# A two-layer Perceiver block on one core: how the rows of the two mixtures of experts travel, and the order of layer 1's context products

**Trace summary.** One profiled execution on the slowest core, in us unless ns is written; L12 is line 12 of the kernel. 1 busy time (PEld: TensorE's weight loads), 2 busy tenths in 40 slices (PEclk: granted clock), 3 DMA queues, 4 the chain that ended last, 5 costly groups with the idle time before them and its releaser, 6 DMA issues. The chain is left out here.

```text
span 2088.3 us, 39146 instructions
## 1 busy us (share of the span) xinstructions
PE 1801.2 (86%) x14792; PEld 1333.6 (64%) x14793; DVE 947.7 (45%) x1520; ACT 611.9 (29%) x1292; POOL 458.2 (22%) x358
## 2 busy tenths in 40 slices
PE   7999999999687787559999958686399999999993
PEld 5777777777445445348888823334288888888883
DVE  3344444444426335417458044445507473747702
ACT  2333333333211010125555401111133333333331
POOL 1111111110001010143343230000523332323324
PEclk9999999999887797679999968887699999999997
DMA  8711111110020000246447267221705363645404
GB/s 253 287 49 37 34 40 40 40 30 20 18 98 3 3 2 3 68 161 195 150 159 247 91 218 262 74 97 43 253 21 181 107 196 114 196 140 181 141 21 131
DMA packets 121700, 229.95 MB, mean 110 GB/s; under 512 B 9416, under 2 KB 30024, under 8 KB 121616
## 3 DMA queue, kind: packets, MB, share of 16 engines
q1 hardware_dynamic: 102960, 187.30, 27.2%
q10 hardware_dynamic: 13536, 24.65, 3.6%
q0 software_dynamic: 5120, 16.78, 2.4%
HBM read 193.51 MB, written 35.19 MB: 110 GB/s over the span
## 5 line engine op out<-in xcount | busy, mean ns | idle before, releaser
L1311 POOL TENSOR_TENSOR x_hl<-rows,x_hh 128x512 fp32r<-128x512 f32 x138 | 197.7, 1433 | 400.1 <-ACT x_hh L1360 400.1
L1269 DVE CAST x_w1h<-x_stage 128x1024 fp32r<-128x1024 f32 x96 | 104.8, 1092 | 291.0 <-PE x_HP L1411 290.1
L1428 PE MATMUL x_YP<-x_w2l,x_hh 128*128 128x512 f32 x552 | 228.3, 414 | 0.5 <-ACT rows L1366 0.5
L1406 PE MATMUL x_HP<-x_w1l,x_xh 128*128 128x512 f32 x552 | 221.4, 401 | 3.7 <-ACT x_xh L1339 3.7
L1407 PE MATMUL x_HP<-x_w1h,x_xh 128*128 128x512 f32 x552 | 217.4, 394 | 0.0
L1429 PE MATMUL x_YP<-x_w2h,x_hh 128*128 128x512 f32 x552 | 217.0, 393 | 0.0
L1345 ACT ACTIVATE rows<-x_HP 128x512 f32<-128x512 f32 x138 | 82.6, 599 | 387.1 <-PE x_HP L1411 387.1
L303 POOL TENSOR_TENSOR c_ctxl<-c_raw,c_ctxh 128x1024 fp32r<-128x1024 f32 x30 | 71.2, 2376 | 388.3 <-ACT c_ctxh L459 388.3
L1411 PE MATMUL x_HP<-x_w1h,x_xl 128*128 128x512 f32 x552 | 149.3, 393 | 0.0
L1432 PE MATMUL x_YP<-x_w2h,x_hl 128*128 128x512 f32 x552 | 148.6, 391 | 0.0
L1271 DVE TENSOR_TENSOR x_w1l<-x_stage,x_w1h 128x1024 fp32r<-128x1024 f32 x96 | 135.2, 1408 | 7.2
(11 more groups left out here) (255 smaller groups left out, 3100.0 us busy)
## 6 DMA issues: line engine op xcount, KB each, us to landing
x_stage<-in_w SPq DMA_DIRECT2D x192, 512.0 KB, 4.1
l_ctxT<-in_ctxT SPq DMA_DIRECT2D x32, 516.0 KB, 7.6
c_raw<-in_ctxT SPq DMA_DIRECT2D x32, 512.0 KB, 4.1
l_ctxn<-in_ctx SPq DMA_DIRECT2D x32, 512.0 KB, 6.3
sent<-c_zero SPq DMA_DIRECT2D x2, 6144.0 KB, 30.4
rows<-sent ACTq DMA_DIRECT2D x48, 256.0 KB, 3.2
back<-rows ACTq DMA_DIRECT2D x46, 256.0 KB, 2.5
c_maskt<-in_mask SPq DMA_DIRECT2D x8, 514.0 KB
```

Of the source, the lines that this page charges most:

```text
L1269: dve.tensor_copy(high, stage[:, q % RING])
L1311: pool.tensor_tensor(hl[:, 4 * c:4 * c + 4, :].rearrange("p k n -> p (k n)"), g[c % 2], hh[:, 4 * c:4 * c + 4, :].rearrange("p k n -> p (k ...
L1406: pe.matmul(HP[:, c % 2, :], xh[:, k, :], w1l[:, k, cols], start=(k == 0), stop=False)
L1428: pe.matmul(YP[:, 0, :], hh[:, k, :], w2l[:, k, :], start=(k == 0), stop=False)
```

**Starting point.**

| what | us |
|---|---|
| median of three runs (lowest, highest) | 2092.43 (2092.16, 2096.76) |
| profiled execution, its span | 2090.12, 2088.3 |
| TensorE busy, VectorE, ScalarE, GpSimd | 1801.2, 947.7, 611.9, 458.2 |
| mean granted TensorE clock | 0.916 of full speed |
| mixture 0: slots known (VectorE's cast to `slot`) | at 880.22 |
| mixture 0: ScalarE copies the first transposed rows | at 911.69 |
| mixture 0: rows transposed for one tile, for the next | at 1063.93, at 1076.21 |
| mixture 0: a subtraction of GpSimd (`x_xl`) between them and the end of it | at 1068.52, 1.29 long |
| splitting one weight piece (cast, subtraction) | 0.69 + 1.22 |
| wait of VectorE for the gathers of the ends, both mixtures | 105.2 |

**Task.**

```python
x = x + L0_xattn(layernorm(x), ctx_1024, ...)      # 16 heads, 257 context rows per batch entry
x = x + L0_attn(layernorm(x), ...)
x = x + L0_ffn(layernorm(x), ...)                  # hs + 0.3 * mixture 0: 8 experts, top 2, 512 -> 1024 -> 512, biases
# L1_xattn: qkm = q @ k^T * scale; out = qkm @ v; softmax(out) over the features
x = x + L1_xattn(layernorm(x), ctx_1024, ctx_1024)
x = x + L1_attn(layernorm(x), ...)                 # 2 heads of 128, rope, causal
# L1_ffn, mixture 1: 8 experts, top 2, 512 -> 2048 -> 512
#   logits = xf @ router_w^T; top_w, top_i = top_k(softmax(logits), 2); top_w /= sum(top_w)
#   h = gelu(xf @ w1[e]); y = h @ w2[e]; out = sum over the token's two experts of top_w * y
x = x + L1_ffn(layernorm(x), ...)
```

**Change tried.** The mixtures no longer move rows to slots. VectorE builds one-hot tables of lane and tile, and 16 small products turn them into two maps, `row_of` (the token of each slot) and `gate_of` (its weight); a scan over the token tiles replaces the serial loop of additions. The normed rows are stored once, in order, by the phase before. Each tile gathers its rows by `row_of`, and ScalarE's copy of y multiplies by `gate_of`. A buffer `sums` is set to x, and each tile's y is scattered into it by an accumulating DMA, one after the other. At the end of mixture 0 x is read back, and at the end of mixture 1 `sums` is copied to the output. The zero fill of `sent` goes, and GpSimd's program is unrolled. In layer 1 the products with the context now go through the contraction steps outermost and the four batch entries innermost.

```diff
-        self.slot = self.sb("slot", [P, 2, T], U32)
+        self.row_of = self.sb("row_of", [P, ST], U32)
+        self.gate_of = self.sb("gate_of", [P, ST])
         self.gate = self.sb("gate", [P, T, 2])
         self.expert_of = self.sb("expert_of", [1, ST], I32)
         self.tiles_before = self.sb("tiles_before", [1, E], I32)
         dram = lambda name, rows: nc.dram_tensor(name, [rows, D], F32, kind="Internal").ap()
-        self.sent = [dram(f"sent{n}", (ST + 1) * P) for n in range(2)]
+
+        self.rows_out = dram("rows_out", (T + 1) * P)
+        self.sums = [dram(f"sums{n}", (T + 1) * P) for n in range(2)]
         self.v_last = nc.dram_tensor("v_last", [B, D], F32, kind="Internal").ap()
-        self.back = [dram(f"back{n}", ST * P) for n in range(2)]
...
-            for sent in core.sent:
-                sp.dma_start(sent.rearrange("(t p) d -> p t d", p=P),
-                             zero[:].unsqueeze(1).to_broadcast([P, ST + 1, D])).then_inc(rows_cleared, 16)
+            for spare in (core.rows_out, *core.sums):
+                sp.dma_start(spare[T * P:(T + 1) * P, :], zero[:]).then_inc(rows_cleared, 16)
...
+            for t in range(T):
+                sp.wait_ge(r_free[t % SL], USES * (t // SL) + UO + 2)
+                sp.dma_start(core.rows_out[P * t:P * t + P, :], core.rows[:, t, :]).then_inc(rows_stored, 16)
+            sp.wait_ge(rows_stored, 16 * T)
...
-            dve.tensor_tensor(both[:], pick[:, 0], pick[:, 1], ALU.add).then_inc(picked, 1)
+            dve.wait_ge(pads_set, 1)
+            dve.tensor_tensor(scan[0][:, 4:4 + T, :], pick[:, 0], pick[:, 1], ALU.add).then_inc(picked, 1)
+            for i, back in enumerate((1, 2, 4)):
+                dve.drain()
+                op = dve.tensor_tensor(scan[i + 1][:, 4:4 + T, :], scan[i][:, 4:4 + T, :], scan[i][:, 4 - back:4 + T - back, :],
+                                       ALU.add)
+            op.then_inc(scanned, 1)
...
-            for t in range(T):
-                dve.drain()
-                dve.tensor_tensor(off[:, t + 1, :], off[:, t, :], RP[:, 1, E * t:E * t + E], ALU.add)
...
+            dve.tensor_scalar(near[:], slotf[:], -63.5, ROUND, ALU.add, ALU.add)
+            dve.drain()
+            dve.scalar_tensor_tensor(minus_lane[:], near[:], ROUND, slotf[:], ALU.subtract, ALU.subtract)
+            dve.tensor_scalar(tile128[:], near[:], ROUND, None, ALU.subtract)
+            dve.drain()
+            dve.scalar_tensor_tensor(tile_hot, tab("tile_id").unsqueeze(1).to_broadcast([P, 2 * T, ST]), float(P),
+                                     tile128[:].unsqueeze(2).to_broadcast([P, 2 * T, ST]), ALU.mult, ALU.is_equal)
+            dve.tensor_tensor(row_part[:].rearrange("p (k t) -> p k t", k=2), minus_lane[:].rearrange("p (k t) -> p k t", k=2),
+                              tab("token").unsqueeze(1).to_broadcast([P, 2, T]), ALU.add)
+            dve.drain()
+            dve.tensor_tensor(told[:, :, 0:ST], tile_hot, row_part[:].unsqueeze(2).to_broadcast([P, 2 * T, ST]), ALU.mult)
+            dve.tensor_tensor(told[:, :, ST:2 * ST].rearrange("p (k t) m -> p k t m", k=2),
+                              tile_hot.rearrange("p (k t) m -> p k t m", k=2),
+                              core.gate[:].rearrange("p t k -> p k t").unsqueeze(3).to_broadcast([P, 2, T, ST]), ALU.mult)
+            for k in range(2):
+                dve.tensor_tensor(lane_hot[:, T * k:T * k + T, :], tab("minus_lane").unsqueeze(1).to_broadcast([P, T, P]),
+                                  minus_lane[:, T * k:T * k + T].unsqueeze(2).to_broadcast([P, T, P]), ALU.is_equal)\
+                   .then_inc(mapped, 1)
...
+            dve.wait_ge(map_made, 1)
+            dve.tensor_copy(core.row_of[:], RP[:, 1, 0:ST]).then_inc(rows_known, 1)
+            dve.tensor_copy(core.gate_of[:], RP[:, 1, ST:2 * ST]).then_inc(gates_known, 1)
...
+                    if first and q == RING - 1:
+                        sp.dma_start(core.sums[n][0:T * P, :].rearrange("(t p) d -> p t d", p=P), x[:]).then_inc(sums_set, 16)
...
-            sp.wait_ge(sent, 16 * 2 * T)
             with sp.Fori(1, E) as e:
                 loads(e, False)
             if prefetch:
                 prefetch(sp)
+            sp.wait_ge(y_added, 16 * ST)
             if out is not None:
+                sp.dma_start(out, core.sums[n][0:T * P, :]).then_inc(stored, 16)
+                sp.wait_ge(stored, 16)
+            else:
                 for t in range(T):
-                    sp.wait_ge(weighed, 2 * t + 2)
-                    sp.dma_start(out[t * P:t * P + P, :], x[:, t, :]).then_inc(stored, 16)
-                sp.wait_ge(stored, 16 * T)
+                    sp.dma_start(x[:, t, :], core.sums[n][P * t:P * t + P, :]).then_inc(x_in[t], 16)
...
-                for c in range(2):
-                    dve.wait_ge(mixT_made, c + 1)
-                    dve.tensor_copy(mixT[:, 4 * c:4 * c + 4, :].rearrange("p t n -> p (t n)"), TP[0:E, c, :]).then_inc(mixT_copied, 1)
-            for t in range(T):
-                if biased:
-                    dve.drain()
+                for t in range(T):
                     dve.wait_ge(b2_made, t + 1)
+                    dve.wait_ge(x_in[t], 16)
                     dve.tensor_tensor(x[:, t, :], x[:, t, :], RP[:, t % 2, :], ALU.add).then_inc(b2_added, 1)
-                for k in range(2):
-                    r = (2 * t + k) % (2 * RING)
-                    dve.drain()
-                    dve.wait_ge(come[r], 16 * ((2 * t + k) // (2 * RING)) + 16)
-                    dve.scalar_tensor_tensor(x[:, t, :], stage[:, r // 2, r % 2, :], core.gate[:, t, k:k + 1], x[:, t, :],
-                                             ALU.mult, ALU.add).then_inc(weighed, 1)
 
         @block.gpsimd
         def _(pool):
-            pool.wait_ge(routed, 1)
-            for t in range(T):
-                for k in range(2):
-                    pool.indirect_dma_start(core.sent[n], bass.IndirectOffsetOnAxis(ap=core.slot[:, k, t:t + 1], axis=0),
-                                            core.rows[:, t, :], None).then_inc(sent, 16)
+            for pads in scan:
+                op = pool.memset(pads[:], 0.0)
+            op.then_inc(pads_set, 1)
+
+            def gather(m):
+                pool.wait_ge(xT_made, m)
+                pool.indirect_dma_start(xg, None, core.rows_out,
+                                        bass.IndirectOffsetOnAxis(ap=core.row_of[:, m:m + 1], axis=0)).then_inc(rows_in, 16)
+
+            def scatter(m):
+
+                pool.wait_ge(y_copied, m + 2)
+                if m == 0:
+                    pool.wait_ge(sums_set, 16)
+                else:
+                    pool.wait_ge(y_added, 16 * m)
+                pool.indirect_dma_start(core.sums[n], bass.IndirectOffsetOnAxis(ap=core.row_of[:, m:m + 1], axis=0),
+                                        y, None, compute_op=ALU.add).then_inc(y_added, 16)
 
             def low_x(m):
                 pool.wait_ge(xh_made, m + 1)
                                    ALU.subtract).then_inc(xl_made, 1)
 
             def ahead(m, c, e):
+                if c == 0 and m >= 2:
+                    scatter(m - 2)
                 if opens_next(m, c):
                     low_x(m + 1)
+                    if m + 2 < ST:
+                        gather(m + 2)
 
             def middle(m, c, e):
                 pool.wait_ge(hh_made, NC * m + c + 1)
                 pool.tensor_tensor(hl[:, 4 * c:4 * c + 4, :].rearrange("p k n -> p (k n)"), g[c % 2],
                                    hh[:, 4 * c:4 * c + 4, :].rearrange("p k n -> p (k n)").bitcast(F32), ALU.subtract)\
                     .then_inc(hl_made, 1)
+            def end(m, c, e):
+                if m == ST - 1 and c == 0:
+                    scatter(ST - 2)
+
+            pool.wait_ge(rows_known, 1)
+            gather(0)
             low_x(0)
-            run_tiles(pool, lambda m: None, ahead, middle, lambda m, c, e: None)
-
-            pool.wait_ge(y_stored, 16 * ST)
-            pool.wait_ge(split, PIECES * E)
-            for i in range(2 * T):
-                r = i % (2 * RING)
-                if i >= 2 * RING:
-                    pool.wait_ge(weighed, i - 2 * RING + 1)
-                pool.indirect_dma_start(stage[:, r // 2, r % 2, :], None, core.back[n],
-                                        bass.IndirectOffsetOnAxis(ap=core.slot[:, i % 2, i // 2:i // 2 + 1], axis=0)).then_inc(come[r], 16)
+            gather(1)
+            run_tiles(pool, lambda m: None, ahead, middle, end, unrolled=True)
+            scatter(ST - 1)
...
-            def fetch(m):
-                act.dma_start(xg, core.sent[n][ds(m * P, P), :]).then_inc(rows_in, 16)
-
             def x_T(m):
 
                 act.wait_ge(xT_made, m + 1)
                 act.activation(xf, XP[:, 0, :], ACT.Copy).then_inc(xf_made, 1)
-                fetch(m + 1)
...
-                    wait_count(act, y_stored, 16 * m)
```

(145 more changed lines are left out.)

17 lines of the change are left out of this document (6 added, 11 removed).

**Forecast.** The prediction took latency around the two mixtures, not their products, to bound the kernel where the change acts. Its terms were 21 + 24 + 10 + 10 + 10 - 3 = 72 us won, so 2020 us, range 1998 to 2046.

**After the run.** Change in run time: -3.5%.

The kernel after takes 2018.52 us (median of four runs, 2015.0 to 2026.44) against 2092.3 us (four runs, 2091.67 to 2096.76): a ratio of 0.9648, 95% interval 0.9617 to 0.968. The profiled execution took 2019.07 us, its span is 2017.2 us. The forecast was 2020 us.

The account below looks back on a forecast made before the run.

Parts of the forecast that it names:

- 5 us for building the maps: Mixture starts: the map costs about 5 us more of VectorE and small products, after which one gather is enough.
- about 10 us from the old slots to the first transpose: Mixture starts: first transpose about 10 us after the slots were known before; 21 us won in mixture 0, 24 in mixture 1.
- the 31.5 us that the forecast took for mixture 0's start before: Mixture 0's start: latency of 31.5 us before the change, of which 21 us would be won.
- 35.2 less 10: Mixture 1's start: 35.2 us from slots to first transpose before, about 10 after; 24 of 26 us counted as won.
- 3 us in mixture 0 and 2 in mixture 1: Taken back: 3 us for GpSimd's gather in mixture 0's tiles; in mixture 1, weight splitting (2 us a piece) no longer hidden.
- The forecast's three terms for this end: Mixture 0's end: scatter about 6 us, eight loads about 11, hand-over 3, about 21 instead of 31.0; 10 us won.
- 10 were counted: Mixture 1's end: one scatter and a 2 MB copy take about 21 us instead of 32; 10 us won.
- let only 10 us of them count: Layer 1's context scores: about half the time, 2 us a tile, 16 in all; 10 count because the phase waits on VectorE.
- counted as nothing: Zero fill: removing it, like the off-path moves, was put at no gain.
- The way to a slower kernel: Mixture 0's 23 tiles: adding scatters of 16 us each add nearly 4 us a tile, 85 in all, 2105 us; slower: chance 0.03.

**Why the prediction was right.**

**The main cause.** The starts and ends of the two mixtures were chains of 16 indirect DMAs each, issued one after another by GpSimd, with nothing for TensorE to do. After the change one gather of 128 rows opens a mixture, one adding scatter closes it together with plain transfers (eight loads of x, or one copy to the output), and nearly all the others lie under the products. With everything of the change but layer 1's new order the kernel took 2033.4 us against 2095.1 for the kernel before, 61.8 us less. Between the traces of the kernels before and after the whole change the two starts became 18.7 and 23.5 us shorter and the two ends 9.1 and 16.7 us, and the tiles between them 5.3 and 6.3 us longer. The chain is shown from the other side too: with half of the transfers left out of the kernel before, it took 2051.6 us against 2092.5, and its trace gave 10.9 and 11.0 us at the two starts and 10.8 and 10.2 us at the two ends. The rest of the gain is layer 1's: with the order of the context scores alone the kernel before took 2076.4 instead of 2092.5 us. Unrolling GpSimd's program is part of the change and has no run of its own.

**The starts: right in kind, a little too large.** The forecast put 5 us for building the maps and about 10 us from the old slots to the first transpose. The maps cost 7.5 us more than the slots did (from VectorE's first maximum to `row_of` 18.02 us in mixture 0, to `slot` 10.55 before), as VectorE waits 5.04 us at the end for the small products. The slot numbers themselves came 3 us earlier against the first maximum (7.4 us instead of 10.5, with the scan in place of the serial loop), so making and copying out the maps took about 10.6 us. Its products ran at the lower of TensorE's two levels: the granted clock was 0.50 from 871.2 to 889.2 us, that is 1.2 GHz, after it had stood at 0.68 in the 11 us before and with TensorE busy for 2.7 us from 871.2 to 883.0. From the maps to the first transpose it is 4.1 us. Together these are 11.6 us, and 18.7 us were won in mixture 0 where 21 were forecast. 1.2 us of this difference is a reading: the 31.5 us that the forecast took for mixture 0's start before run to ScalarE's copy at 911.69, but the transpose, which it compared with, began at 910.54, 30.3 us after the slots. In mixture 1 23.5 us were won of 24 forecast. There the working has a slip: 35.2 less 10 is 25 and not 26, so that its own terms give 23.

**What was taken back in the first tiles was sized too small.** The forecast allowed 3 us in mixture 0 and 2 in mixture 1; the tiles took 5.3 and 6.3 us longer. In mixture 1 TensorE waits 4.14 us for the first piece of second weights, because VectorE begins to split only after the maps and no scatter chain hides it now. The first products behind that wait took 0.63 us against 0.39 before it. Splitting two pieces during VectorE's wait for the maps took this out in the trace (560.98 us for the tiles instead of 568.19), and 1.9 us of it were lost again to a longer wait for the first gather. In the medians it can't be seen (2018.7 and 2018.5 us, each over a spread of 11 us). In mixture 0 the 3 us were meant for GpSimd's gathers holding each tile; they hardly did: its low parts of x came 12.32 us apart from 943.02 to 1127.83 us, 12.28 before, which makes about 0.8 us over 20 tiles. About 2 us of the 5.3 lie in the last y, which ScalarE copied at 1187.80 though its last products began at 1184.82 and took 1.07: it waited for the scatter of the tile before, issued only at 1183.31, behind a subtraction on GpSimd. Another 1.6 us is a wait for the second gather at 903.00, and 0.6 us were lost once between the low parts at 1127.83 and 1140.71 us.

**The ends: mixture 0 as forecast, mixture 1 better.** Mixture 0's end took 21.9 us (21 forecast) but for another reason: the first tile of x was there at 1195.93, 7.2 us after the last scatter was issued, and then VectorE's additions came 1.7 us apart, each waiting for a bias product of TensorE, again at a granted clock near 0.5. The eight loads, issued together in 3.65 us, did not set the pace. The forecast's three terms for this end (6, 11 and 3 us) also add up to 20 and not 21. Mixture 1's end took 15.3 us where 21 were forecast: the scatter was over after 4.5 us and the copy of 2 MB after 9.8, where about 6 and 15 had been put. Of the 32 us before, this forecast would have left 11 us to win, and 10 were counted.

**Layer 1: the size and above all the share on the path were put too low.** The forecast had the scores at half their time, 2 us a tile and 16 us in all, and let only 10 us of them count because the phase waits much on VectorE. TensorE's time for all scores fell by 19.5 us (from 40.42 to 20.93), and the phase became 16.2 us shorter, so five sixths of it counted and not five eighths. The scores went from 8.25 to 3.69 us for two tiles, and at the lower clock from 5.63 to 3.08 for one. ScalarE, which copies them for the steps that follow, waited 36.7 us for them before and 17.8 after. Neighbouring products that write different 32 partitions of the result overlap more: a record of one of them is as long as before (0.38 us), but in the two tiles' rows they start every 0.058 us instead of 0.129. The Trainium skill, "TensorE: Matmul & The Clock Gate", Part 3, says that products placed in different column groups run at the same time, and gives 2.38 times for three such tiles. The trace agrees in kind: the new order is 8.25 / 3.69 = 2.24 times as fast with four groups, which is less than the page has for three. With the entries outermost four products in a row went to the same partitions; the second product has only two in a row and showed no gain (1.94 and 1.92 us a tile). That the number in a row decides it is argued, as the two differ in their width too (257 and 512 columns).

**The zero fill: counted as nothing, which is true of this change and not of the fill.** Removing it won nothing visible: the second phase begins at 570.37 us before and 570.42 after. But with the fill put back into the kernel after it took 2029.5 us against 2018.5 (the executions, 2022 to 2036 and 2015 to 2026 us, overlap), and with a second fill the kernel before took 2126.6 against 2095.1. The context loads stand behind the fill in the same queue: with two fills they were issued 31 us later, and TensorE then waited 35.2 us instead of 2.4. ScalarE, which casts the loaded context, waited 6.0 us with one fill, 9.6 with the fill 4 us later and 38.8 with two, TensorE 3.6 us less each time: that was the reserve. The Trainium skill, "DMA: Bandwidth & Descriptors", section "Queues, rings and completion order", says that a DMA engine takes the descriptors of one ring in their order. The trace agrees as far as it shows this: SyncE needed 31.17 us to issue the two added fills and came to the loads only then. Why the kernel after with the fill has executions at 2022 and at 2035 us stays open, as the trace is of one at 2022.

**The way to a slower kernel did not come.** Adding scatters of 16 us each would have held every tile; they landed in 4.9 us in the median and 8.4 at most.

That 72 us were forecast and 71.1 came owes much to luck: the starts and the tiles gave 11 us less than forecast, the ends 6 more and layer 1 6 more. The mechanisms held, but several sizes were well off.

**What to carry to other kernels.**

Where a stage begins or ends with a chain of indirect DMAs that one engine issues, count the chain alone: here 1.3 to 2.0 us each, 16 in a row, four times. Move the indirection into the tiles' own loads and stores, which the products hide, and look next at what the chain had been hiding, here the first weights. Where small products write different 32-partition groups of the result, let neighbours differ in the group, and put the contraction steps outside. A bulk store that looks hidden can be at the edge of what the loads behind it in its queue allow, so look at how long the first user of those loads waits, and at the reserve behind it, before calling it free.

**What the runs showed that was not expected.**

The cost of a bulk fill in a load queue began only when a reserve was used up: 12.6 MB cost the first phase nothing visible when issued at 46.7 us, 7.0 us when issued 4 us later, and 38 us (608.53 against 570.37) when doubled. To issue an indirect DMA took GpSimd 1.6 us while VectorE was splitting weights and 0.96 after it had stopped, in the same chain of mixture 0. An adding scatter of 128 rows took 1.68 us to issue and 4.9 to land, against 0.99 and 3.6 of a gather.
